# First expert mixture computed by blocks of picked rows, and block results scattered to places by token

### What is the reference?

```python
# first mixture: 8 experts of 176 columns, 2 picked for a token, a shared part of 704 columns with a gate
probs = softmax(h @ w_router); top_w, top_i = top_k(probs, 2)
routed = sum over the 2 picks of top_w * (silu(h @ w_gate_e) * (h @ w_up_e)) @ w_down_e
shared = (silu(h @ w_sh_gate) * (h @ w_sh_up)) @ w_sh_down * sigmoid(h @ w_sh_eg)
x = x + tanh(g) * (u + routed + shared)
# second mixture: 14 experts of 176 columns, 2 picked, a shared part of 352 columns without a gate
```

### What was edited?

The first mixture is now staged like the second: its shared part is 6 dense tiles, and the rows picked for the 8 experts are scattered into at most 23 blocks. The weights of these experts are laid out anew in DRAM at the start of the program. The split of weights for two of the dense tiles moves from GpSimd to VectorE, and the key work of the cross attention moves from the dense steps to the blocks, with its turned heads in banks 0 to 3. Each scattered row now carries two more numbers, its token and its second expert. From them VectorE computes, for each block, the place by token and pick to which each result row goes (three small operations), and GpSimd scatters the block's results there with one indirect DMA, in both mixtures. SyncE's store of a block and the 16 indirect gathers are gone; SyncE loads the results by token with 8 plain loads. The diff, cut to its core:

```diff
-BLOCKS1 = TOPK * N // P + E1 - 1
-FE1 = tiles_of(E1, 0)
-DENSE1 = FT1 - E1 * F // P
+EXPERTS = (E0, E1)
+BLOCKS = tuple(TOPK * N // P + e - 1 for e in EXPERTS)
+FE = tuple(tiles_of(e, 0) for e in EXPERTS)
+FIRST = tuple(e * F // P for e in EXPERTS)
+DENSE = (FT0 - FIRST[0], FT1 - FIRST[1])
+STEPS = (0, 2 * DENSE[0])
 FH = F // 2
+ROW = D + 2
...
+        xbuf = [nc.dram_tensor(f"rows_by_slot{n}", (BLOCKS[n], P, ROW), F32).ap() for n in range(2)]
+        ybuf = [nc.dram_tensor(f"outs_by_pick{n}", (TOPK * N + BLOCKS[n] * P, D), F32).ap() for n in range(2)]
...
+            for n, src in enumerate((a["moe0"], a["moe1"])):
+                for g in range(4):
+                    sp.dma_start(gu[n][:, g, :].rearrange("p (f c) -> p f c", c=P),
+                                 src[0:FE[n], :, g * P:(g + 1) * P].rearrange("f p c -> p f c")).then_inc(relaid[n], 16)
+                sp.dma_start(dn[n].rearrange("(f p) n -> f p n", p=P), src[0:FE[n], :, 2 * D:3 * D]).then_inc(relaid[n], 16)
...
-            def block_rows(b):
+            def block_rows(layer, b):
                 if b >= 4:
-                    sp.wait_ge(bx_turned, b - 3)
-                sp.dma_start(xrow[b % 4], xbuf[b, :, :])\
-                  .then_inc(ld_xrow[b % 4], 16)
-            def block_out(b):
-                sp.wait_ge(by_ready, b + 1)
-                sp.dma_start(ybuf[b, :, :], yrow[b % 4])\
-                  .then_inc(y_sent[b % 4], 16)
-            def blocks():
-                sp.wait_ge(relaid, 80)
-                sp.wait_ge(blocks_ready, 1)
+                    sp.wait_ge(bx_turned[layer], b - 3)
+                    sp.wait_ge(dest_ready[layer], b - 3)
+                sp.dma_start(xrow[b % 4], xbuf[layer][b, :, :]).then_inc(ld_xrow[b % 4], 16)
+            def blocks(layer):
+                sp.wait_ge(relaid[layer], 80)
+                sp.wait_ge(blocks_ready, layer + 1)
+                if layer == 0:
+                    sp.wait_ge(x_updated, 5)
+                    sp.wait_ge(vT_done, 1)
                 for b in range(5):
-                    block_weights(b)
-                sp.wait_ge(scattered, 16 * B * TOPK)
+                    block_weights(layer, b)
+                sp.wait_ge(scattered, (layer + 1) * 16 * B * TOPK)
                 for b in range(3):
-                    block_rows(b)
-                for b in range(BLOCKS1):
-                    if b + 3 < BLOCKS1:
-                        block_rows(b + 3)
-                    if b and b + 4 < BLOCKS1:
-                        block_weights(b + 4)
-                    if b:
-                        block_out(b - 1)
-                block_out(BLOCKS1 - 1)
...
+                    block_rows(layer, b)
+                for b in range(BLOCKS[layer]):
+                    if b + 3 < BLOCKS[layer]:
+                        block_rows(layer, b + 3)
+                    if b and b + 4 < BLOCKS[layer]:
+                        block_weights(layer, b + 4)
+                picks = ybuf[layer][0:TOPK * N, :].rearrange("(j t p) n -> p t j n", t=B, j=TOPK)
+                for b in range(BLOCKS[layer] - 4, BLOCKS[layer]):
+                    sp.wait_ge(y_sent[b % 4], 16 * uses(layer, b, 4))
+                for t in range(B):
+                    sp.dma_start(yback[:, t, :, :], picks[:, t, :, :]).then_inc(gathered[t], 16)
+            for n in range(DENSE[0]):
+                dense_load(0, n)
+            blocks(0)
+            dense_load(1, 0)
+            dense_load(1, 1)
             turn_probs()
-            dense_load(2)
-            blocks()
+            dense_load(1, 2)
+            blocks(1)
...
+            def turn_keys(t):
+                pe.wait_ge(keys_stacked, t + 1)
+                if t < 2:
+                    pe.wait_ge(dense_added[0], B)
                 else:
-                    pe.wait_ge(side_ready, t * 2 + 1)
-                for h in range(8):
-                    last = tr(bank16(7)[0:STACK, h * P:(h + 1) * P], stack[:, 8 * c + h, :], identb[:, :])
+                    pe.wait_ge(side_ready, 2 * t - 2)
+                for h in range(H):
+                    last = tr(bank16(2 * (t % 2) + h // 8)[0:STACK, (h % 8) * P:(h % 8 + 1) * P], stack[:, t % 2, h, :],
+                              identb[:, :])
                 last.then_inc(keys_turned, 1)
...
+                def blocks():
                     turn_block(0)
                     turn_block(1)
                     block_hidden(0)
-                    for b in range(BLOCKS1):
-                        if b + 2 < BLOCKS1:
+                    for b in range(BLOCKS[layer]):
+                        if b + 2 < BLOCKS[layer]:
                             turn_block(b + 2)
-                        if b + 1 < BLOCKS1:
+                        if b + 1 < BLOCKS[layer]:
                             block_hidden(b + 1)
                         block_down(b)
+                        if layer == 0 and b >= 5 and b % 2 and b < 5 + 2 * B:
+                            turn_keys((b - 5) // 2)
...
-                def two_tiles(ft, i):
-                    keys = since(i, 1)
-                    if keys:
-                        turn_keys(i - 1, 0)
-                    hidden(ft, i, 0, 1)
-                    if keys:
-                        turn_keys(i - 1, 1)
-                    down(ft, i, 0, 0)
-                    hidden(ft + 1, i, 1, 0)
-                    down(ft, i, 0, 1)
-                    hidden(ft + 1, i, 1, 1)
-                    down(ft + 1, i, 1, 0)
-                    hidden(ft + 2, i + 1, 0, 0)
-                    down(ft + 1, i, 1, 1)
...
+            def block_out(layer, b):
+                act.wait_ge(by_done[layer], b + 1)
                 if b >= 4:
-                    act.wait_ge(y_sent[b % 4], 16 * (b // 4))
-                f(yrow[b % 4], bank(7)[:, 0:D], ACT.Copy).then_inc(by_ready, 1)
...
+                    act.wait_ge(y_sent[b % 4], 16 * uses(layer, b - 4, 4))
+                f(yrow[b % 4], bank(7)[:, 0:D], ACT.Copy).then_inc(by_ready[layer], 1)
+            def blocks(layer):
+                block_columns(layer, 0)
+                block_columns(layer, 1)
+                block_silu(layer, 0)
+                for b in range(BLOCKS[layer]):
+                    if b + 2 < BLOCKS[layer]:
+                        block_columns(layer, b + 2)
+                    if b + 1 < BLOCKS[layer]:
+                        block_silu(layer, b + 1)
+                    block_out(layer, b)
+                    if layer == 0:
+                        if 2 <= b < 2 + 2 * B:
+                            round_keys((b - 2) // 2, b % 2)
+                        if b >= 6 and b % 2 == 0 and b < 6 + 2 * B:
+                            keys_out((b - 6) // 2)
...
+            def dense_split(layer, n):
+                slot, nth = n % 2, HELD[layer][n % 2] + n // 2
+                dve.wait_ge(ld_wm[slot], 16 * (nth + 1))
+                dve.wait_ge(down_done, STEPS[layer] + 2 * (n - 2) + 2)
+                cp(wm_hi[:, slot, :], wm[:, slot, :]).then_inc(w_split[slot], 1)
+                dve.wait_ge(w_split[slot], 4 * nth + 1)
+                tt(wm_lo[:, slot, :], wm[:, slot, :], wm_hi[:, slot, :], ALU.subtract).then_inc(w_split[slot], 3)
+            def block_steps(layer, between=lambda b: None):
+                def destination(b):
+                    n = b % 4
+                    dve.wait_ge(ld_xrow[n], 16 * uses(layer, b, 4))
+                    if b >= 4:
+                        dve.wait_ge(y_sent[n], 16 * uses(layer, b - 4, 4))
+                    link(ts(dplace[:, 0, n:n + 1], xrow[n][:, D + 1:ROW], bexp[:, 1, b:b + 1], float(N), ALU.is_equal, ALU.mult))
+                    link(tt(dplace[:, 1, n:n + 1], dplace[:, 0, n:n + 1], xrow[n][:, D:D + 1], ALU.add))
+                    cp(dsti[:, n:n + 1], dplace[:, 1, n:n + 1]).then_inc(dest_ready[layer], 1)
+                for b in range(BLOCKS[layer]):
+                    destination(b)
+                    dve.wait_ge(gu_done[layer], b + 1)
+                    dve.wait_ge(bsilu_done[layer], b + 1)
+                    if b >= 3:
+                        dve.wait_ge(by_done[layer], b - 2)
+                    tt(hidT[b % 3], bank(5 + b % 2)[0:FH, 2 * P:4 * P], sgb[b % 2], ALU.mult).then_inc(bhid_ready[layer], 1)
+                    between(b)
+            def add_back(layer, tiles):
+                for t in tiles:
+                    dve.wait_ge(gathered[t], 16 * layer + 16)
+                    link(stt(X[:, t, :], yback[:, t, 0, :], gw[:, t, 0:1], X[:, t, :], ALU.mult, ALU.add))
+                    last = stt(X[:, t, :], yback[:, t, 1, :], gw[:, t, 1:2], X[:, t, :], ALU.mult, ALU.add)
+                    if t % 2:
+                        last.then_inc(moe_used, 1)
...
+            softmax(0, E0, lambda: dense_step(0, 0, 0))
             link(cp(key[:, :, 0:E0], rc[:, :, 0:E0]))
             link(cp(wgt[:, :, 0:E0], rc[:, :, 0:E0]))
             link(ts(one[:, :], one[:, :], 1.0, None, ALU.add))
...
             combine(0, E0)
```

(227 more changed lines are left out.)

384 lines of the change are left out of this document (113 added, 271 removed).

### What does the profiler show before the change?

How to read it: one execution, slowest core, us unless ns; L and a number is a source line. 1 busy time by engine, 2 the same in 40 slices (tenths; PEclk the granted TensorE clock), 3 DMA queues, 4 the chain that set the end, 5 groups by cost and what they waited for, 6 DMA issues and landing times.

```text
span 822.8 us, 13340 instructions
## 1 busy us (share of the span) xinstructions
PE 680.8 (83%) x4190; PEld 478.3 (58%) x4217; DVE 538.6 (65%) x970; ACT 354.6 (43%) x666; POOL 203.2 (25%) x302
## 2 busy tenths in 40 slices
PE   2998599999778999999876888788888679889860
PEld 1435366666566888888763344444444558877750
DVE  5997666676657777787784887888888676111113
ACT  1213133444352223222238888888888511333320
POOL 3660011315002344443120111111111325000015
PEclk9999889999759999999986555555555569999985
DMA  8940600000010111110101999999999326687834
GB/s 289 318 138 1 223 1 1 0 0 1 1 65 20 39 38 38 57 39 20 39 1 31 181 173 176 168 174 174 169 170 177 67 67 200 172 239 232 243 107 134
DMA packets 193404, 90.22 MB, mean 110 GB/s; under 512 B 139615, under 2 KB 189007, under 8 KB 193359
## 3 DMA queue, kind: packets, MB, share of 16 engines
q1 hardware_dynamic: 190719, 85.14, 43.7%
q0 software_dynamic: 1536, 4.20, 1.6%
q10 hardware_dynamic: 1104, 0.34, 0.2%
HBM read 45.34 MB, written 18.61 MB: 78 GB/s over the span
## 4 chain that ended last, share of the span: by engine, by line
PE 45%; issue 20%; DVE 10%; DMA 8%; ACT 7%; POOL 5%; SPq 3%; POOLq 0%; ACTq 0%; DVEq 0%
PE psum L746 13%; PE psum L791 7%; DMA area<-rows_by_slot 4%; ACT CT L1283 3%; POOL nbias L1957 3%; DMA area<-CT 3%; PE psum L836 3%; PE psum L582 2%; PE psum L618 2%; PE psum L583 2%; PE psum L669 2%; PE psum L585 2%; POOL keys L1980 2%; PE psum L540 1%; PE psum L639 1%
## 5 line engine op out<-in xcount | busy, mean ns | idle before, releaser
L1725 DVE TENSOR_REDUCE peaks<-psum 128x1 f32<-128x1024 f32 x128 | 154.6, 1220 | 40.3 <-PE psum L953 35.1
L1283 ACT ACTIVATE CT<-psum,nbias,qs 128x1024 int16<-128x1024 f32 x128 | 153.2, 1201 | 27.6 <-POOL nbias L1957 22.0
L953 PE MATMUL psum<-keys,area 96*128 96x512 bf16 x256 | 127.8, 602 | 33.5 <-ACT CT L1283 30.1
L967 PEld LDWEIGHTS psum<-VI,area 128*128 128x128 f16 x1024 | 56.1, 113 | 70.6 <-issue 59.3
L1957 POOL TENSOR_SCALAR nbias<-peaks,qs 128x1 f32<-128x1 f32 x128 | 33.9, 264 | 183.8 <-DVE peaks L1725 165.9
L746 PE MATMUL psum<-HT_hi,wm_hi 128*128 128x512 f32 x160 | 67.3, 420 | 1.8 <-ACT area L1222 1.0
L1868 DVE TENSOR_TENSOR area<-psum,area 88x256 f32<-88x256 f32 x29 | 12.2, 420 | 82.9 <-ACT area L1182 78.5
L746 PE MATMUL psum<-HT_lo,wm_hi 128*128 128x512 f32 x160 | 65.8, 411 | 0.0
L746 PE MATMUL psum<-HT_hi,wm_lo 128*128 128x512 f32 x160 | 65.1, 407 | 0.0
L1924 POOL TENSOR_TENSOR wm_hi<-wm,unit 128x512 fp32r<-128x512 f32 (+1 forms) x38 | 32.1, 846 | 131.0 <-PE psum L746 73.1
L836 PE MATMUL psum<-area 128*88 128x128 f32 x464 | 55.4, 273 | 0.0
(11 more groups left out here) (255 smaller groups left out, 1396.9 us busy)
## 6 DMA issues: line engine op xcount, KB each, us to landing
area<-gate_up_by_row SPq DMA_DIRECT2D x29, 352.0 KB
wm<-in_moe SPq DMA_DIRECT2D x20, 384.0 KB, 3.1
gate_up_by_row<-in_moe SPq DMA_DIRECT2D x4, 1280.0 KB, 12.0
area<-down_by_row SPq DMA_DIRECT2D x29, 176.0 KB
rows_by_slot<-CT SPq DMA_DIRECT2D x1, 3712.0 KB, 13.1
area<-rows_by_slot SPq DMA_DIRECT2D x29, 128.0 KB, 4.1
outs_by_slot<-area SPq DMA_DIRECT2D x29, 128.0 KB, 4.2
down_by_row<-in_moe SPq DMA_DIRECT2D x1, 2560.0 KB, 16.6
```

The costliest lines, as they stand in the source:

```text
L953: last = mm(bank(logit_bank(n, h) + c), QS[:, u, :] if isinstance(u, int) else QS[:, bass.ds(u, 1), :].rearrange("p a c -> p (a c)"), KS[: ...
L967: last = mm(bank(6 + h // 8)[:, (h % 8) * HD:(h % 8 + 1) * HD], pbT[:, h % 8, c, :], VI[:, c, h * HD:(h + 1) * HD], start=(c == 0), stop=( ...
L1283: f(e16[:, h % 4, :], psum[:, at:at + 2, :].rearrange("p a n -> p (a n)"), ACT.Exp, bias=nbias[:, h % 4:h % 4 + 1], scale=qs[:, u:u + 1] i ...
L1725: red(peaks[:, h % 4:h % 4 + 1], psum[:, at:at + 2, :].rearrange("p a n -> p (a n)"), AX.X, ALU.max, negate=True).then_inc(peak_found, 1)
```

### How long did it take before?

| what | value |
|---|---|
| time, median of 3 runs (range) | 825.41 us (824.01 to 826.04) |
| the profiled execution's own time | 824.58 us |
| its span | 822.8 us |
| PE busy | 680.8 us, 83% of the span |
| DVE busy | 538.6 us, 65% |
| ACT busy | 354.6 us, 43% |
| POOL busy | 203.2 us, 25% |
| data moved | 90.22 MB |

### What was expected?

TensorE was taken to set the pace of the first mixture, where both layers meet. From 825.4 us, 2 us (first layer), 11 us (second layer's tail) and 3 us (waits for rows) were subtracted, giving 809 us, range 793 to 825 us.

### What happened to the run time?

The edit saved 4.2% of the run time.

The changed kernel takes 791.49 us (median of 4 runs, 790.41 to 794.62) against 825.40 us: a ratio of 0.9577 (95% interval 0.9545 to 0.961), 34 us faster. The profiled execution took 790.41 us, with a span of 788.5 us.

What follows compares the result with a forecast made beforehand.

Steps and rivals of the forecast that it cites:

- The direction: Whole kernel: faster, with a chance of 0.83, against 0.06 within 0.3% and 0.11 slower.
- the second layer: Second mixture: 11 us gained after its last block and perhaps 3 us fewer waits for rows.
- the first layer: First mixture: gains only about 2 us, from fewer products but a slower chain of small steps.
- A shorter tail: End of the second mixture: 24 us of gathers become about 13 us of one scatter and 8 loads, gaining 11 us.
- a store out of SyncE's queue: Second mixture's blocks: rows are asked for earlier, saving perhaps 3 us of the waits.
- 4.0 us for a block of the first mixture: 23 blocks, every second with key work: 4.0 us each against 3.3 us in the second mixture, 92 us in all.
- strongest case for a slower time: First mixture: key work and blocks wait for one another on three engines, 5 us a block, 23 us more, 832 us.
- The dense part: First mixture: eleven half steps of 4.2 us from 251 us on, plus a few us of stalls, end near 302 us.
- The return of results with its additions: End of the first mixture: last block's scatter, loads and additions take some 10 us after 394 us.
- the 2 us of gain: First mixture: the stage ends about where it ended before, gaining only about 2 us.

### Why was the prediction too cautious?

The change was forecast to save 16 us, to 809 us with a range from 793 us; it saved 34 us, to 791.49 us. The direction and the second layer were right; the first layer was forecast to gain 2 us and gained 19.

**The main cause.** The return path (results scattered by token with one DMA for a block, then 8 plain loads, in place of stores by slot and 16 gathers) is worth 26 of the 34 us: with the old one put back in both mixtures the kernel took 817.95 us, and its ratio to the kernel before rose from 0.9577 to 0.9889. With it put back in the second alone the kernel took 807.43 us, a ratio of 0.9757, so 15 us lie in the second mixture and 11 in the first. The intervals leave each of these numbers open by some 5 to 6 us; the stretches in the traces give 15 and 11 as well. The other 9 us were not taken back by a run. They are a remainder, and stand for what 23 blocks save over 11 of the 17 dense tiles: the stretch up to the cross attention fell by 19 us, 8 more than the 11 of its return path.

**The second layer was right.** A shorter tail (11 us) and a store out of SyncE's queue (3 us) were forecast. The stretch from the last block's gate and up product to the end fell from 32.2 to 21.2 us, and the blocks from 92.7 to 89.7 us; with the old return path put back in this layer alone they took 92.8 us again. In the old tail 16 gathers follow each other on GpSimd, 0.95 us each with 0.30 us between, 20 us in all, and only VectorE's additions and the stores of X run beside them. In the new one the last scatter lands 2.43 us after it starts, and 8 plain loads, issued within 3.96 us, bring all 2 MB. On a DMA from GpSimd the Trainium skill, "DMA: Bandwidth & Descriptors", section "Anatomy of one DMA — SWDGE (gpsimd) path", gives about 2.0 us fixed plus the bytes at 436 GB/s, an estimate of 2.3 us for the 128 KB of a block; the 2.43 us of the trace agree. The scatters issued while blocks still ran took longer, about 5 us in the median.

**The step that failed: 4.0 us for a block of the first mixture.** The forecast took the 3.3 us that a block had cost in the second mixture and added 0.7 us for the key work that now runs between blocks. The trace shows 3.29 us a block, and 78.2 us from the end of the dense part to the last product where 92 were forecast. The 3.3 us were no price of work, although the forecast itself read waits for rows in them. TensorE's own work on a block takes 2.83 us; the rest was waiting for rows, which SyncE asks for behind weights in its in-order queue. TensorE's own share of the key work, 8.5 us in all or 0.4 us a block, fell into these waits, so that it was busy for 73.34 of the 76.40 us of these blocks, and the shares of VectorE and ScalarE ran beside it:

- With VectorE's and ScalarE's share of it cut to a sixteenth, the blocks took as long as in the changed kernel (72.9 us from first to last, against 72.5 us).
- With 14 of the 16 transposes of a key tile left out, TensorE had 6.3 us less to do, but the blocks only fell by 2 us, and the waits ahead of their transposes grew from 2.5 to 6.1 us.
- With rows asked for six blocks ahead instead of three, the waits went, and the price of key work came to light: blocks with a key tile to turn took 3.73 us, those without 2.83 us. The kernel took 777.30 us, a ratio of 0.9397.

The hand-over of key work between three engines, with which the forecast also made its strongest case for a slower time (5 us a block, 832 us), cost nothing that could be measured: the share of VectorE and ScalarE was free, and once nothing waited for rows a tile of keys cost 3.73 - 2.83 = 0.9 us, about the 8.5 / 8 = 1.1 us that TensorE is busy turning it.

**Three smaller terms of the first layer.** The dense part ended at 298.2 us where 302 was forecast: 2.6 us of that because its second step began at 248.78 us and not at the 251.42 us counted from, the rest because the stalls were shorter than estimated. The return of results with its additions took 16.3 us, from 376.4 us to 392.7 us, where 10 were forecast, though the forecast put a scatter and the loads alone at 13 us in the second layer. And the 2 us of gain, with an end at 394 + 10 = 404 us, had the stage before ending near 406 us, with its last matmuls, while its last additions to X end at 411.7 us, behind statistics that stand ahead of them on VectorE. With the blocks' 92 - 78.2 = 13.8 us the terms sum to 3.8 + 13.8 - 6.3 + 5.7 = 17 us, the amount by which the first layer was missed. The error of the return was hidden by that of the old end: 6.3 and 5.7 us cancel by luck.

### What carries over to other kernels?

A pace read from a loop is work plus waits; before new work is added to it, split the two, since work for engines that idle in those waits can be free until the waits are removed, as 0.4 us a block was here. Where results have to come back in another order, scattering each block as it is finished hides all but the last scatter, while gathering after the last block puts every gather on the path: here 26 us in two places. And where a queue issues in order, a small load that is needed soon should be asked for several steps ahead, before the large loads that wait for a free buffer: three more row buffers took the ratio from 0.9577 to 0.9397, another 15 us.

### What did the runs show of the hardware?

Windows of the kernel after, and below them one of the kernel with seven row buffers (window, its length, busy us of PE, PEld, DVE, ACT and POOL, granted clock, DMA share, GB/s):

```profile
299.60:376.00 76.40, 73.34 (x630) 67.44 (x629) 45.87 (x169) 47.72 (x121) 20.95 (x22) 1.00 0.70 197
376.00:388.00 12.00, 0.39 (x2) 0.00 (x0) 4.88 (x12) 1.67 (x2) 3.22 (x3) 0.67 0.62 200
```

```profile
301.90:374.30 72.40, 71.83 (x630) 67.97 (x629) 45.61 (x169) 47.38 (x121) 20.98 (x22) 1.00 0.73 203
```

The granted clock was 1.00 in the blocks of the first mixture, its upper level of 2.4 GHz, as in the dense tiles that they replaced (0.99 from 251 to 405 us before); from 376 to 388 us, with 0.39 us of work for TensorE while results came back, its mean was 0.67. When rows were asked for earlier, the DMA engines were hardly busier (a share of 0.73 after 0.70), while TensorE's idle time fell from 3.06 us (73.34 busy of 76.40) to 0.57 us (71.83 of 72.40). The loads of rows, 4.3 us from issue to landing at 129 KB and 5.6 us when asked for earlier, were slow to land, but the rate of transfer was not what held the blocks up.
